# First stage of a graph layer: x in 1 MB pieces, the preparation between the groups

### What does this kernel compute?

```
h    = relu(layernorm(x))                       # per row
feat = h
mean, var = feat.mean(axis=0), feat.var(axis=0) # over all rows
h    = (feat - mean) * rsqrt(var + EPS) * gamma + beta
a_in  = segment_sum((h @ W_in  + b_in )[src] * iw[:, None], dst)
a_out = segment_sum((h @ W_out + b_out)[dst] * ow[:, None], src)
xi = concatenate((a_in, a_out), axis=1) @ W_x2i + b_x2i
hh = h @ W_h2h
i_i, i_n = split(xi, 2, axis=1);  h_i, h_n = split(hh, 2, axis=1)
input_gate, new_gate = sigmoid(i_i + h_i), tanh(i_n + h_n)
out = x + new_gate + input_gate * (h - new_gate)
```

### What does the change do?

x is loaded in pieces of 1 MB (two groups, eight rows to a partition) into four double slots, two of them in xs and two in the part of pres that the second stage uses for its results. A group of the third stage takes, of each 1 MB piece, one half of every partition's rows. Sync's queue starts with two x pieces, then the weight matrices, then the other pieces; the edges and the small vectors go to GpSimd's queue, ahead of the clears. The transposes and products of the preparation move between the groups (after groups 3, 7, 8, 10, 11, 13 and 14), with two PSUM banks of their own, so that the groups' transposes have three pairs of banks instead of four; the copies of those products go from VectorE to ScalarE. Loops over the groups are unrolled. Clears go three at a time; the gathers of the first four tiles come after 24 of them, those of the next three behind the last.

```diff
+    X_SLOTS = 2 * SLOTS
+    DOUBLES = FULL // 2
+    T_SLOTS = 3
+    assert FULL == 2 * DOUBLES + 1 and SLOTS % 2 == 0
...
-    CLEARS_AHEAD = 2
+    CLEARS_AHEAD = 3
...
-    x_full = x[0:FULL * GROUP, :].rearrange("(g p r) f -> p g (r f)", p=P, r=ROWS)
-    x_rest = x[FULL * GROUP:N, :].rearrange("(p r) f -> p (r f)", r=REST_ROWS)
-    out_full = out[0:FULL * GROUP, :].rearrange("(g p r) f -> p g (r f)", p=P, r=ROWS)
-    out_rest = out[FULL * GROUP:N, :].rearrange("(p r) f -> p (r f)", r=REST_ROWS)
-    pre_full = pre[0:FULL * GROUP, :].rearrange("(g p r) f -> p g (r f)", p=P, r=ROWS)
-    pre_rest = pre[FULL * GROUP:N, :].rearrange("(p r) f -> p (r f)", r=REST_ROWS)
+    def by_group(a):
+        pairs = a[0:2 * DOUBLES * GROUP, :].rearrange("(g p h r) f -> p g h (r f)", p=P, h=2, r=ROWS)
+        last = a[2 * DOUBLES * GROUP:FULL * GROUP, :].rearrange("(p r) f -> p (r f)", r=ROWS)
+        rest = a[FULL * GROUP:N, :].rearrange("(p r) f -> p (r f)", r=REST_ROWS)
+        return pairs, last, rest
+    x_groups, out_groups, pre_groups = by_group(x), by_group(out), by_group(pre)
+    x_doubles = x[0:2 * DOUBLES * GROUP, :].rearrange("(g p r) f -> g p (r f)", p=P, r=2 * ROWS)
+    def rows_of(groups, group, turn, b):
+        pairs, last, rest = groups
+        if isinstance(group, int) and group >= 2 * DOUBLES:
+            return last if group == FULL - 1 else rest
+        return pairs[:, bass.ds(turn * (SLOTS // 2) + b // 2, 1), b % 2, :].rearrange("p a f -> p (a f)")
...
-        Wmsg = hs[:, 0].rearrange("p (d c) n -> p d c n", d=2)
-        WmsgT = hs[:, 1].rearrange("p (d c) n -> p d c n", d=2)
...
-        assert CLEAR * H2 <= GATHERED
+        assert CLEAR * H2 <= GATHERED and 2 * 2 * KC * D <= NEW - GATHERED and 2 * SLOTS * H2 == SLOTS * ROWS * D
+        Wmsg, WmsgT = [pres_flat[:, GATHERED + k * 2 * KC * D:GATHERED + (k + 1) * 2 * KC * D].rearrange("p (d c n) -> p d c n", d=2, c=KC)
+                       for k in range(2)]
+        x1 = [xs[:, b] for b in range(SLOTS)] + [
+            pres_flat[:, NEW + b * ROWS * D:NEW + (b + 1) * ROWS * D].rearrange("p (r f) -> p r f", r=ROWS) for b in range(SLOTS)]
+        x1_double = [xs[:, 2 * k:2 * k + 2].rearrange("p b r f -> p (b r f)") for k in range(SLOTS // 2)] + [
+            pres_flat[:, NEW + k * 2 * ROWS * D:NEW + (k + 1) * 2 * ROWS * D] for k in range(SLOTS // 2)]
...
-        hT_ps1 = [[bank[2 * s + c] for c in range(KC)] for s in range(SLOTS)]
+        hT_ps1 = [[bank[2 * s + c] for c in range(KC)] for s in range(T_SLOTS)]
+        prep_ps = bank[2 * T_SLOTS:2 * T_SLOTS + 2]
...
-        def over_groups(engine, step):
...
+        def over_groups(step):
+            for group in range(GROUPS):
+                step(group, group % SLOTS)
+        AT_EDGES, AT_TABLES, AT_WT, AT_M = 3, 7, 8, (10, 11, 13, 14)
...
-            sp.wait_ge(pads_set, 2)
...
-            def load1(group, turn, b):
-                before(sp, h_ready, group, SLOTS)
...
-            over_groups(sp, load1)
+            def load1(k):
+                before(sp, h_ready, 2 * k + 1, X_SLOTS)
+                sp.dma_start(x1_double[k % SLOTS], x_doubles[k]).then_inc(x_in[k % SLOTS], 16)
+            for k in range(SLOTS // 2):
+                load1(k)
+            sp.dma_start(Wmsg[:, IN], W_in.rearrange("(c p) n -> p c n", p=P)).then_inc(matrices_in, 16)
+            sp.dma_start(Wmsg[:, OUT], W_out.rearrange("(c p) n -> p c n", p=P)).then_inc(matrices_in, 16)
+            for d in range(2):
+                sp.dma_start(Wx[:, d], W_x2i[d * D:(d + 1) * D, :].rearrange("(c p) n -> p c n", p=P)).then_inc(matrices_in, 16)
+            sp.dma_start(Wh[:], W_h2h.rearrange("(c p) n -> p c n", p=P)).then_inc(matrices_in, 16)
+            for k in range(SLOTS // 2, DOUBLES):
+                load1(k)
+            sp.wait_ge(h_ready, 2 * DOUBLES - X_SLOTS + 2)
+            sp.dma_start(flat(x1[0]), x_groups[1]).then_inc(x_in[0], 16)
+            sp.dma_start(flat(x1[1][0:REST_P, 0:REST_ROWS]), x_groups[2]).then_inc(x_in[0], 16)
...
-            pool.wait_ge(blank_set, 1)
-            for k in range(CLEARS_AHEAD):
-                pool.dma_start(pre_by_p[:, k * CLEAR * H2:(k + 1) * CLEAR * H2], blank).then_inc(pre_cleared[k], 16)
-            pool.dma_start(Wmsg[:, IN], W_in.rearrange("(c p) n -> p c n", p=P)).then_inc(weights_in, 16)
...
             for a, where in ((gamma, gb[:, 0]), (beta, gb[:, 1]), (b_in, bmsg[:, IN]), (b_out, bmsg[:, OUT])):
                 for c in range(KC):
                     pool.dma_start(where[:, c:c + 1], a[c * P:(c + 1) * P].rearrange("(p o) -> p o", o=1)).then_inc(weights_in, 16)
-            with pool.Fori(1, CLEARS // CLEARS_AHEAD) as i:
-                for k in range(CLEARS_AHEAD):
-                    pool.wait_ge(pre_cleared[k], i * 16)
-                    pool.dma_start(pre_by_p[:, bass.ds((i * CLEARS_AHEAD + k) * (CLEAR * H2), CLEAR * H2)],
-                                   blank).then_inc(pre_cleared[k], 16)
-            for k, (r, n) in enumerate(REST_CLEARS):
-                pool.dma_start(pre_by_p[:, r * H2:(r + n) * H2], blank[:, 0:n * H2]).then_inc(rest_cleared, 16)
+            pool.wait_ge(blank_set, 1)
+            pool.wait_ge(matrices_in, 5 * 16)
+            for k in range(CLEARS_AHEAD):
+                pool.dma_start(pre_by_p[:, k * CLEAR * H2:(k + 1) * CLEAR * H2], blank).then_inc(pre_cleared[k], 16)
+            def clears(first, last):
+                with pool.Fori(first, last) as i:
+                    for k in range(CLEARS_AHEAD):
+                        pool.wait_ge(pre_cleared[k], i * 16)
+                        pool.dma_start(pre_by_p[:, bass.ds((i * CLEARS_AHEAD + k) * (CLEAR * H2), CLEAR * H2)],
+                                       blank).then_inc(pre_cleared[k], 16)
+            clears(1, 8)
...
             pool.wait_ge(edge_tables, 1)
-            for t in range(GATHERS_AHEAD):
+            pool.wait_ge(M_ready, 2 * KC)
+            for t in range(SLOTS):
+                for d in range(2):
+                    gather(t, d)
+            clears(8, CLEARS // CLEARS_AHEAD)
+            for k, (r, n) in enumerate(REST_CLEARS):
+                pool.dma_start(pre_by_p[:, r * H2:(r + n) * H2], blank[:, 0:n * H2]).then_inc(rest_cleared, 16)
+            for t in range(SLOTS, GATHERS_AHEAD):
                 for d in range(2):
                     gather(t, d)
...
-            act.wait_ge(M_ready, 2 * KC)
...
+            def save_products(group):
+                if group == AT_WT + 2:
+                    for d in range(2):
+                        act.wait_ge(WT_ready, d + 1)
+                        nc.scalar.copy(WmsgT[:, d], prep_ps[d].rearrange("p (c n) -> p c n", c=KC)).then_inc(WT_saved, 1)
+                for k, at in enumerate(AT_M):
+                    if group == at + 2:
+                        act.wait_ge(M_ready, k + 1)
+                        nc.scalar.copy(M[:, k // KC, k % KC, :], prep_ps[k % 2]).then_inc(M_saved, 1)
+            def nodes1(group, b):
                 n_p, n_r = size(group)
                 act.wait_ge(var_ready, group + 1)
                 nc.scalar.activation(ln_std[0:n_p, b, 0:n_r], ln_mv[0:n_p, b, 0:n_r, 1], ACT.Sqrt,
                                      bias=eps_col[0:n_p, :]).then_inc(std_ready, 1)
                 if not is_first(group):
                     relu1(group - 1, (b - 1) % SLOTS)
+                save_products(group)
             def relu1(group, b):
                 act.wait_ge(ln_ready, group + 1)
                 before(act, hT_ready, group, SLOTS)
-                relu_rows(group, hs[:, b], xs[:, b], 0, size(group)[1]).then_inc(h_ready, 1)
-            over_groups(act, nodes1)
+                relu_rows(group, hs[:, b], x1[group % X_SLOTS], 0, size(group)[1]).then_inc(h_ready, 1)
+            over_groups(nodes1)
...
-            def nodes1(group, turn, b):
+            def nodes1(group, b):
                 n_p, n_r = size(group)
                 last = (b - 1) % SLOTS
-                dve.wait_ge(x_in[b], turn * 16 + 16)
+                double, rows = group // 2, x1[group % X_SLOTS]
+                dve.wait_ge(x_in[double % SLOTS], (double // SLOTS) * 16 + (16 if double < DOUBLES else 32))
                 for j in range(n_r):
-                    ins = v.bn_stats(ln_stats[0:n_p, b, j, :], xs[0:n_p, b, j, :])
+                    ins = v.bn_stats(ln_stats[0:n_p, b, j, :], rows[0:n_p, j, :])
                 ins.then_inc(stats_ready, 1)
-                if not is_first(group):
+                if group > 0:
                     factor(group - 1, last)
-                done = value(dve, group + 1)
-                dve.wait_ge(pool_const, 1)
-                dve.wait_ge(stats_ready, done)
+                dve.wait_ge(stats_ready, group + 1)
                 for j in range(n_r):
                     ins = v.bn_aggr(ln_mv[0:n_p, b, j, :], ln_stats[0:n_p, b, j, :])
                 ins.then_inc(var_ready, 1)
-                if not is_first(group):
```

(133 more changed lines are left out.)

### Where does the old version spend its time?

The page is one execution under the profiler, slowest core; times in us unless marked ns, Lnnn a source line. Parts: engine busy times, 40 slices in busy tenths (PEclk is TensorE's granted clock), DMA queues, the critical chain, the costliest instruction groups (busy, mean ns, idle before and its releaser), DMA issues.

```text
span 2423.4 us, 41404 instructions
## 1 busy us (share of the span) xinstructions
PE 2120.8 (88%) x9840; PEld 1602.3 (66%) x9840; DVE 2158.5 (89%) x7506; ACT 1549.8 (64%) x3059; POOL 1758.7 (73%) x1201
## 2 busy tenths in 40 slices
PE   2555554799999999999999999998899998999997
PEld 1444443477777777777777777776677776777775
DVE  3888887899999999999999999996799999999998
ACT  1666665566666666666666666666577766777764
POOL 2111112388888888888888888886899999999997
PEclk9555555799999999999999999999899999999999
DMA  8999998488888887788888888887688988888985
GB/s 307 399 393 397 403 394 330 122 125 124 124 124 125 125 124 125 124 124 124 124 124 125 125 124 124 124 124 109 222 303 294 299 288 274 283 298 296 302 291 182
DMA packets 147901, 517.78 MB, mean 214 GB/s; under 512 B 20828, under 2 KB 21608, under 8 KB 122856
## 3 DMA queue, kind: packets, MB, share of 16 engines
q0 software_dynamic: 90576, 260.37, 52.1%
q1 hardware_dynamic: 57240, 256.43, 30.9%
HBM read 259.73 MB, written 256.98 MB: 213 GB/s over the span
## 4 chain that ended last, share of the span: by engine, by line
DMA 35%; POOL 24%; DVE 22%; issue 11%; ACT 4%; PE 2%; SPq 1%; DVEq 0%; POOLq 0%; ACTq 0%
DMA pre_gates<-pres,rows_u 25%; DMA xs<-in_x 8%; POOL pres L476 6%; POOL hs L511 4%; POOL g L521 3%; DVE psum L950 3%; POOL hs L516 3%; ACT hs L544 2%; POOL M L511 2%; POOL pre_gates L490 2%; DVE ln_stats L756 2%; DVE e_stats L841 2%; POOL merge L521 2%; DVE out_lo L828 2%; POOL more_results L521 1%
## 5 line engine op out<-in xcount | busy, mean ns | idle before, releaser
L490 POOL DMA_INDIRECT pre_gates<-pres,rows_u x392 | 616.4, 1572 | 143.1 <-issue 119.8
L476 POOL DMA_INDIRECT pres<-in_x,gather_cols x392 | 384.1, 980 | 154.3 <-DMA pre_gates<-pres,rows_u 97.8
L1030 PE MATMUL psum<-ident,hs 128*128 128x128 f32 (+1 forms) x782 | 191.2, 426 | 180.6 <-ACT hs L544 180.5
L1059 PE MATMUL psum<-Wh_hi,gT_hi 128*128 128x512 f32 (+1 forms) x782 | 326.2, 417 | 7.4 <-DVE g L972 2.5
L1059 PE MATMUL psum<-M_hi,gT_hi 128*128 128x512 f32 x784 | 327.3, 417 | 0.0
L1061 PE MATMUL psum<-M_hi,gT_lo 128*128 128x512 f32 x784 | 311.4, 397 | 0.0
L1061 PE MATMUL psum<-Wh_hi,gT_lo 128*128 128x512 f32 (+1 forms) x782 | 310.7, 397 | 0.0
L1060 PE MATMUL psum<-Wh_lo,gT_hi 128*128 128x512 f32 (+1 forms) x782 | 310.6, 397 | 0.0
L1060 PE MATMUL psum<-M_lo,gT_hi 128*128 128x512 f32 x784 | 310.1, 396 | 0.0
L1030 PEld LDWEIGHTS psum<-ident,hs 128*128 128x128 f32 (+1 forms) x782 | 153.0, 223 | 219.3 <-issue 160.6
L466 POOL DMA_DIRECT2D pre_gates<-pres x94 | 50.1, 533 | 328.6 <-DMA pre_gates<-pres 328.4
(11 more groups left out here) (165 smaller groups left out, 5505.0 us busy)
## 6 DMA issues: line engine op xcount, KB each, us to landing
pre_gates<-pres POOLq DMA_DIRECT2D x98, 1024.0 KB, 7.4
pres<-pre_gates SPq DMA_DIRECT2D x97, 1024.0 KB, 7.7
xs<-in_x SPq DMA_DIRECT2D x146, 512.0 KB, 7.2
out<-g SPq DMA_DIRECT2D x49, 512.0 KB, 8.0
Wx<-in_x SPq DMA_DIRECT2D x24, 512.0 KB, 9.1
out<-merge SPq DMA_DIRECT2D x24, 512.0 KB, 9.0
out<-more_results SPq DMA_DIRECT2D x24, 512.0 KB, 8.1
pres<-in_x,gather_cols POOLq DMA_INDIRECT x392, 3.7
```

Source lines behind the costliest of these rows:

```text
L476: nc.gpsimd.indirect_dma_start(out=xg[d][t % SLOTS], out_offset=None, in_=x, in_offset=bass.IndirectOffsetOnAxis(ap=gather_cols[:, t, d:d ...
L490: nc.gpsimd.indirect_dma_start(out=pre, out_offset=bass.IndirectOffsetOnAxis(ap=rows_u[:, t % SLOTS, d:d + 1], axis=0), in_=pre_new[d][t % ...
L1030: ins = transpose(hT_ps1[b][c][:, j * n_p:(j + 1) * n_p], hs[0:n_p, b, j, c * P:(c + 1) * P], ident[0:n_p, 0:n_p])
L1059: mm(to, left_hi, right_hi, start=first, stop=False)
```

### How fast was the old version?

| | |
|---|---|
| time, median of 3 runs | 2426.91 us (2426.61 to 2430.15) |
| the profiled execution's own time | 2425.02 us |
| its span in the profile | 2423.4 us |
| PE, DVE, ACT, POOL busy | 88%, 89%, 64%, 73% of the span |
| DMA: bytes moved, mean rate | 517.78 MB, 214 GB/s |
| queue q0 (GpSimd), q1 (Sync): moved | 260.37 MB, 256.43 MB |
| first and last scatter start | 463.1 us, 1698.4 us |

### What was expected?

The clears, sharing full DMA engines with x, were to bound the first stage: landing near 407 us, plus some 10 us for gathers, first scatter near 417 instead of 463.06. Gain 46 us: 2381 us, range 2366 to 2402.

### Did it help?

Change in run time: -2.5%.

The changed kernel takes 2368.08 us (median of 4 runs, 2365.55 to 2369.04) against 2427.34 us of the kernel before in the same job: 59 us less, a ratio of 0.9752 with a 95% interval of 0.9735 to 0.9769. 2381 us had been forecast, with a range of 2366 to 2402.

The account below looks back on a forecast made before the run.

Parts of the forecast that it names:

- x claims what VectorE can eat: First stage: with eight groups under way instead of four slots, x takes 98 x 3.14 = 308 us, last statistics near 343 us.
- VectorE at 3.14 us a group: First stage: VectorE's own need per group, (330 - 53.9)/88 = 3.14 us, where a group took 3.75.
- moved preparation and stumbles: First stage: some 10 us for moved preparation and 10 for stumbles, added to x's 308 us from a start near 15 us.
- 157 MB at 397 GB/s: First stage's DMA: x 51.2 MB, clears 103, bias and weights 3 take 396 us; clears land near 407 us.
- The gathers behind the last clear: Start of second stage: gathers of tiles 4 to 6 follow the last clear, some 10 us more, first scatter near 417 us.
- The strongest way to the other side: First stage: three clears keep x at its old pace, ending near 410; late gathers add 15 us, 2440 us; slower overall 0.04.

### Why was the prediction right, and where its sizes were off?

**The main cause.** The first stage runs two streams through the same full DMA engines: the loads of x, and the clears, the 1 MB writes of the bias over pre_gates. x is now done long before the clears, so that all the work between the last group and the first scatter lies behind the clears, and the clears run faster because a third one is in flight. The batch statistics start at 312 us instead of 418, the last clear is issued by 390 us, and the first scatter starts at 405 us instead of 463; what follows it is as long as before. The two halves were weighed by taking the third clear away. With two in flight the changed kernel took 2396.6 us, so the third clear is worth 28.6 of the 59 us; the rest of the change, with two clears as before, was worth another 28.6 us against the 2425.2 us of the kernel before in that job.

**The halves need each other.** A third clear alone, put into the kernel before, made it 34 us slower (2455.3 against 2420.9 us). With four slots (buffers of 512 KB for x) the third clear takes DMA time away from x, which is then the last to finish: the batch statistics came 29 us later, and the clears were done 48 us early for nothing. With eight slots and 1 MB pieces x keeps its pace, and the same third clear is a gain.

**x claims what VectorE can eat: right.** The prediction said that the four slots turned over too slowly to claim more of the full DMA engines, and that eight would lift this. VectorE no longer waits for x in mid-stage. With three clears in flight and the DMA engines full, x got 22.7 MB in 190 us (100 to 290 us) through the four slots of the kernel before, 27.5 MB through eight slots with 512 KB pieces, and 33.5 MB, all that VectorE could take, through eight slots with 1 MB pieces. The prediction left out the pieces: with 512 KB pieces in the eight slots VectorE waited 58 us, and the kernel took 2379.5 us. With only four groups in flight besides, it took 2509.7 us, but part of that is the run's own, since VectorE waited there for pairs of loads.

How the engines shared themselves was not settled. Counted from 100 to 290 us, the run with 512 KB pieces moved 7,556 packets on the queue of x beside 7,417 on that of the clears, and the kernel before 7,268 beside 6,723: near one for one, with x in 4 KB and the clears in 8 KB. The Trainium skill, page "DMA: Bandwidth & Descriptors", section "Queues, rings and completion order", says that an engine takes turns between its queues, a packet at a time; these two counts fit it, if the profile's packets are the page's. But in the kernel before with a third clear, where VectorE waited for x too, the counts were 6,232 and 7,676, so turns alone do not give the shares. That the larger packet itself gives x its larger part was not tried apart from the pieces.

**VectorE at 3.14 us a group: too high, without effect.** This had been worked out as 330 us less VectorE's waits for x, over 88 groups. It measured 2.97 us. The waits were not all that the old stretch lost: even a group that found its x there took 3.05 us (202.13 to 205.18 us in the kernel before), and the rest of the difference was not taken apart. The last statistics were expected near 343 us, and the batch statistics started at 312: 17 of the 31 us are the smaller step over 98 groups, the other 14 belong to the 20 us that had been allowed for moved preparation and stumbles. Since x was not what ended last, these 31 us are not in the time: when the preparation was put back ahead of the groups, the batch statistics came 17 us later and the time stayed at 2368.4 us.

**157 MB at 397 GB/s: two errors that nearly cancelled.** The clears' end had been put at 407 us from the bytes of x, the clears, the bias and the weights, and the stage's rate. The rate of the kernel before had been carried over because the DMA share already read 1.01; the third clear was given no gain. The rate was 419 GB/s, and at that rate 157 MB take 375 us instead of 396, 21 us less. Against it stand bytes that were not counted: 163 MB had moved by 400 us, and the 6 MB more are some 15 us at 419 GB/s, by estimate. Most of them are the third stage's first eight x loads (4.2 MB), which now start at 337 us, before the clears are out; gathers are the rest. The last clear landed by some 401 us, 6 us before the 407. So the near hit is in part luck. With the third clear taken away the stage moved 395 GB/s, about the rate that the prediction had used, and the first scatter came at 432 us, 15 us behind the 417 forecast, with a time of 2396.6 instead of 2381 us.

**The gathers behind the last clear: right in kind, too long by some 6 us.** The first scatter was expected some 10 us behind the clears because the rows of the second stage's tile 4 are gathered behind the last one. VectorE did wait 47.4 us for them, to 402.4 us, but they landed about 1 us behind the last clear, and the scatter started at 405. The two times 6 us are the 12 us between the first scatter expected at 417 and the one measured, and with them nearly the whole distance between 2381 and 2368 us. The gathers of the first four tiles, which the change lets pass among the clears, were worth 11.4 us: with all of them behind the clears the kernel took 2379.5 us.

**The strongest way to the other side: half right.** It had been that three clears would hold x at its old pace, 2440 us. The mechanism is real, and the kernel before with a third clear shows it at 2455 us; the eight slots and the larger pieces kept the change out of it.

**What stays open.** Why the rate rises with the third clear while the DMA share reads full in both was not taken apart further. Eight slots alone, with the clears and pieces of before, were not tried. Nor was it tried to hold the third stage's first x loads back until the clears are out, though their 4.2 MB are some 10 us at 419 GB/s, by estimate, ahead of the first scatter. The parts are not a sum either: third clear 28.6 us, pieces 11.4 and early gathers 11.4 were each measured by taking one away from the whole.

### What carries over to other kernels?

Where two streams share full DMA engines, ask behind which of them work still has to be computed; give that one the depth and the larger pieces, and let the other end last, with next to nothing to compute behind it. Here a third clear alone cost 34 us and was worth 28.6 us once x had its slots, so test such parts together as well as alone. An early start is worth nothing to a stream that has time to spare: with the groups started 20 us later the time stayed at 2368 us. And when a stream is to end later than before, count what else may start ahead of it.

### What did the runs show of the hardware?

A DMA share of 1.01 is no sign of the full rate: with two 1 MB clears in flight beside x the engines read 1.00 to 1.01 and moved 395 to 397 GB/s, with three 413 to 420 (100 to 290 us of the first stage; the run with four groups in flight, whose engines were not full all that time, is left out). With two clears x's packets took longer rather than leave the engines free: 47.8% of 16 engines over 190 us for 4,602 packets is 316 ns a packet, with three clears 43.2% for 4,605, 285 ns, at 7.3 KB each; the clears' own packets took 268 and 267 ns. So here the rate under a full share was still raised by one more transfer in flight, which was worth 28.6 us of the kernel's time. Whether a fourth would raise it further was not tried.
